# Expert-pair loops of a macaron MoE block written out as straight-line code, with expert and tile numbers loaded 32 at a time

## What was changed

The hardware loops of TensorE, ScalarE and VectorE over the rounds become Python loops, so that every pair is written out. Pair numbers, and with them the values that semaphores are waited for, are then constants. The numbers of experts and tiles are loaded 32 at a time, when the first of the 32 is used: at the first pair of a stage, and again at the 32nd, for each of the three engines at its own place in the program. The instructions of a pair that compute are the same.

```diff
--- before.py
+++ after.py
@@ -34,6 +34,7 @@
 GROUP, PIECE = 8, 2
 GROUP_DONE = 16 * 2 * (GROUP // PIECE)
 PEELED = 4
+CHUNK = 32
 TURN_ROUNDS = (ST - 4 - PEELED) // UNROLL
 ROUNDS = (NPAIR - 3 - PEELED) // UNROLL
 
@@ -536,13 +537,12 @@
 
                 def gate_up(j, u, e):
 
-                    due = pe.lower_val(j + (base + 1))
                     for k in range(KD):
                         mm = pe.matmul(bank[2 + u][:, 0:2 * I], xsT[:, u, k, :], w_gu[:, bass.ds(e, 1), k, :],
                                        start=(k == 0), stop=(k == KD - 1))
                         if k == 0:
 
-                            mm.wait_op(xsT_copied, due, "sem-ge")
+                            mm.wait_op(xsT_copied, j + base + 1, "sem-ge")
                     mm.then_inc(gu_done, 1)
 
                 def turn_hid(j, u):
@@ -551,19 +551,36 @@
 
                 def down(j, u, e):
 
-                    due = pe.lower_val(j + (base + 1))
                     pe.matmul(bank[5 + u][:, 0:D], hidT[:, u, :], w_d[:, bass.ds(e, 1), :], start=True, stop=True) \
-                        .wait_op(hidT_copied, due, "sem-ge").then_inc(y_done, 1)
+                        .wait_op(hidT_copied, j + base + 1, "sem-ge").then_inc(y_done, 1)
+
+                numbers = {}
+
+                def expert(j):
+
+                    if j not in numbers:
+                        first = j // CHUNK * CHUNK
+                        values = experts_of(first + 2, min(CHUNK, NPAIR - first))
+                        numbers.clear()
+                        numbers.update({first + n: value for n, value in enumerate(values)})
+                    return numbers[j]
+
+                recent = {}
+
+                def expert_of(j):
+
+                    recent[j] = expert(j)
+                    recent.pop(j - 3, None)
+                    return recent[j]
 
                 def pairs(at, count, turn):
 
-                    e = experts_of(at, count + 4)
                     for v in range(count):
                         turn_hid(at + v, v % 2)
                         if turn is not None:
                             turn_x(v, v % XRING, turn + 16 * (v // XRING))
-                        gate_up(at + (v + 2), v % 2, e[4 + v])
-                        down(at + v, v % 2, e[2 + v])
+                        gate_up(at + (v + 2), v % 2, expert_of(at + v + 2))
+                        down(at + v, v % 2, recent[at + v])
 
                 def shared_down(f, b):
 
@@ -577,35 +594,32 @@
 
                     pe.wait_ge(experts_in, 2 * GROUP_DONE)
                 pe.wait_ge(pairs_ready, f + 1)
-                e = experts_of(0, 4)
-
                 pe.wait_ge(sh_clipped, 2 * (f + 1))
                 warm(36)
                 turn_x(0, 0, nth(0))
-                gate_up(0, 0, e[2])
+                gate_up(0, 0, expert_of(0))
                 turn_x(1, 1, nth(1))
                 pe.wait_ge(xsT_kept, f * ST + 1)
                 turn_x(2, 2, nth(2))
-                gate_up(1, 1, e[3])
+                gate_up(1, 1, expert_of(1))
                 pe.wait_ge(xsT_kept, f * ST + 2)
                 turn_x(3, 3, nth(3))
                 pairs(0, PEELED, nth(4))
-                with pe.Fori(0, TURN_ROUNDS) as i:
+                for i in range(TURN_ROUNDS):
 
                     pe.wait_ge(experts_in, i * GROUP_DONE + 2 * GROUP_DONE)
                     pairs(i * UNROLL + PEELED, UNROLL, i * (16 * UNROLL // XRING) + nth(4 + PEELED))
-                with pe.Fori(TURN_ROUNDS, ROUNDS) as i:
+                for i in range(TURN_ROUNDS, ROUNDS):
                     pairs(i * UNROLL + PEELED, UNROLL, None)
                 last = NPAIR - 1
-                e = experts_of(last - 2, 8)
                 turn_hid(last - 2, last % 2)
-                gate_up(last, last % 2, e[4])
-                down(last - 2, last % 2, e[2])
+                gate_up(last, last % 2, expert_of(last))
+                down(last - 2, last % 2, recent[last - 2])
                 for j in range(last - 1, NPAIR):
                     turn_hid(j, j % 2)
                     if j < last:
                         shared_down(f, 0)
-                    down(j, j % 2, e[j - last + 4])
+                    down(j, j % 2, recent[j])
                 for b in range(1, 4):
                     shared_down(f, b)
 
@@ -781,10 +795,21 @@
                         t_tab[0:1, bass.ds(at, count)], engines=(mybir.EngineType.Activation,), min_val=0, max_val=ST - 1,
                         skip_runtime_bounds_check_because="a tile's number is a count of at most ST - 1 boundaries")[1]
 
+                numbers = {}
+
+                def tile(j):
+
+                    if j not in numbers:
+                        first = j // CHUNK * CHUNK
+                        values = tiles_of(first + 1, min(CHUNK, NPAIR - first))
+                        numbers.clear()
+                        numbers.update({first + n: value for n, value in enumerate(values)})
+                    return numbers[j]
+
                 def copy_x(kept, u, t):
 
                     act.wait_ge(xsT_kept, kept)
-                    nc.scalar.copy(xsT[:, u:u + 1], xsT_all[:, bass.ds(t, 1)]).then_inc(xsT_copied, 1)
+                    nc.scalar.copy(xsT[:, u:u + 1], xsT_all[:, bass.ds(tile(t), 1)]).then_inc(xsT_copied, 1)
 
                 def copy_hid(j, u):
                     act.wait_ge(hid_turned, j + (base + 1))
@@ -796,31 +821,28 @@
 
                 def pairs(at, count, keep):
 
-                    t = tiles_of(at + 4, count)
                     for v in range(count):
                         copy_hid(at + v, v % 2)
                         if keep:
                             keep_x(at + (v + 4), v % 2)
-                        copy_x(at + (f * ST + v + 4) if keep else ST * (f + 1), (v + 1) % 2, t[v])
+                        copy_x(at + (f * ST + v + 4) if keep else ST * (f + 1), (v + 1) % 2, at + v + 3)
                         silu(at + (v + 2), v % 2)
 
 
                 act.wait_ge(sh_h_ready, 2 * (f + 1))
                 act.wait_ge(pairs_ready, f + 1)
-                t = tiles_of(0, 4)
-
                 act.wait_ge(xs_turned, f * ST + 1)
                 nc.scalar.copy(xsT[:, 0], bank[0][:, 0:D].rearrange("p (k c) -> p k c", k=KD)).then_inc(xsT_copied, 1)
                 keep_x(0, 0)
                 keep_x(1, 1)
                 for j in range(2):
                     keep_x(2 + j, j)
-                    copy_x(f * ST + j + 2, 1 - j, t[2 + j])
+                    copy_x(f * ST + j + 2, 1 - j, j + 1)
                     silu(j, j)
                 pairs(0, PEELED, True)
-                with act.Fori(0, TURN_ROUNDS) as i:
+                for i in range(TURN_ROUNDS):
                     pairs(i * UNROLL + PEELED, UNROLL, True)
-                with act.Fori(TURN_ROUNDS, ROUNDS) as i:
+                for i in range(TURN_ROUNDS, ROUNDS):
                     pairs(i * UNROLL + PEELED, UNROLL, False)
                 last = NPAIR - 1
                 copy_hid(last - 2, last % 2)
@@ -1125,9 +1147,20 @@
                         t_tab[0:1, bass.ds(at, count)], engines=(mybir.EngineType.DVE,), min_val=0, max_val=ST - 1,
                         skip_runtime_bounds_check_because="a tile's number is a count of at most ST - 1 boundaries")[1]
 
-                def add_y(j, u, t, first=False):
-
-                    y_t = y_all[:, bass.ds(t, 1), :].rearrange("p a d -> p (a d)")
+                numbers = {}
+
+                def tile(j):
+
+                    if j not in numbers:
+                        first = j // CHUNK * CHUNK
+                        values = tiles_of(first + 1, min(CHUNK, NPAIR - first))
+                        numbers.clear()
+                        numbers.update({first + n: value for n, value in enumerate(values)})
+                    return numbers[j]
+
+                def add_y(j, u, first=False):
+
+                    y_t = y_all[:, bass.ds(tile(j), 1), :].rearrange("p a d -> p (a d)")
                     if not first:
                         dve.wait_ge(y_added, j + base)
                     dve.wait_ge(y_done, j + (base + 1))
@@ -1140,22 +1173,20 @@
 
                 def pairs(at, count, first=False):
 
-                    t = tiles_of(at, count + 4)
                     for v in range(count):
                         clip(at + (v + 2), v % 2)
-                        add_y(at + v, v % 2, t[1 + v], first and v == 0)
+                        add_y(at + v, v % 2, first and v == 0)
                         gate(at + (v + 2), v % 2)
 
                 pairs(0, PEELED, f == 0)
-                with dve.Fori(0, ROUNDS) as i:
+                for i in range(ROUNDS):
                     pairs(i * UNROLL + PEELED, UNROLL)
                 last = NPAIR - 1
-                t = tiles_of(last - 2, 4)
                 clip(last, last % 2)
-                add_y(last - 2, last % 2, t[1])
+                add_y(last - 2, last % 2)
                 gate(last, last % 2)
```

(4 more changed lines are left out.)

## The computation

```python
def _clamped_swiglu(x, wg, wu, wd):
    g = jnp.clip(x @ wg.T, -ALPHA, ALPHA)
    u = jnp.clip(x @ wu.T, -ALPHA, ALPHA)
    return jax.nn.silu(g) * u @ wd.T
...
scores = jnp.sqrt(jax.nn.softplus(logits))
_, idx = jax.lax.top_k(scores + expert_bias, K)
topv = jnp.take_along_axis(scores, idx, axis=1)
topv = topv / (topv.sum(axis=-1, keepdims=True) + 1e-20)
...
def body(acc, xs):
    wg, wu, wd, p = xs
    return (acc + p[:, None] * _clamped_swiglu(flat, wg, wu, wd), None)
out, _ = jax.lax.scan(body, jnp.zeros_like(flat), (gate_w, up_w, down_w, probs.T))
out = out + _clamped_swiglu(flat, shared_gate_w, shared_up_w, shared_down_w)
...
x = x + 0.5 * _L0_ffn_ref(_layernorm(x, axis=-1), ...)
x = x + _L0_attn_ref(_layernorm(x, axis=-1), ...)
x = x + 0.5 * _L0_ffn_ref(_layernorm(x, axis=-1), ...)
```

## Where the time went without the edit

| | |
|---|---|
| median of three runs | 459.33 us (459.21 to 460.51) |
| profiled execution | 459.63 us, span 457.9 us |
| busy share: TensorE, VectorE, ScalarE, GpSimd | 84%, 66%, 44%, 40% |
| chain that ended last, by engine | TensorE 66%, VectorE 17%, issue 5%, ScalarE 5%, DMA 4% |
| chain, by line | L541 24%, L555 12%, L550 4% |
| first stage: first L541 to last | 47.5 to about 151 us |
| second stage: first L541 to last | about 325 to 429 us |

### One profiled run, no edit

How to read it: one execution, slowest core, us unless ns; L and a number is a source line. 1 busy time by engine, 2 the same in 40 slices (tenths; PEclk the granted TensorE clock), 3 DMA queues, 4 the chain that set the end, 5 groups by cost and what they waited for, 6 DMA issues and landing times.

```text
span 457.9 us, 8063 instructions
## 1 busy us (share of the span) xinstructions
PE 383.5 (84%) x2352; PEld 299.7 (65%) x2353; DVE 304.0 (66%) x825; ACT 199.7 (44%) x586; POOL 184.8 (40%) x202
## 2 busy tenths in 40 slices
PE   6997899999999609787999999878799999999900
PEld 6686688877778408343568657747688887777700
DVE  5489566667877568986116506588676677777747
ACT  2305465655555115448423433224366665544221
POOL 4027755514666426560002000125755522656634
PEclk9899999999999957998899999988999999999965
DMA  7974495541222372000000100010232210222285
GB/s 253 405 252 155 122 308 175 181 147 46 85 87 80 109 244 87 1 0 0 0 1 0 46 1 0 2 46 3 80 89 74 80 46 18 87 80 92 92 285 175
DMA packets 25563, 46.15 MB, mean 101 GB/s; under 512 B 3648, under 2 KB 16064, under 8 KB 25536
## 3 DMA queue, kind: packets, MB, share of 16 engines
q1 hardware_dynamic: 19392, 29.03, 18.7%
q0 software_dynamic: 6144, 16.79, 11.2%
HBM read 34.27 MB, written 11.53 MB: 100 GB/s over the span
## 4 chain that ended last, share of the span: by engine, by line
PE 66%; DVE 17%; issue 5%; ACT 5%; DMA 4%; POOL 2%; SPq 0%; ACTq 0%; DVEq 0%; POOLq 0%
PE bank L541 24%; PE bank L555 12%; PE bank L656 6%; PE bank L663 5%; DVE x_tok L1176 4%; PE bank L434 4%; PE bank L550 4%; PE bank L525 3%; PE bank L635 3%; DMA arena<-y_rows 3%; DVE arena L999 2%; DVE arena L1200 2%; PE bank L455 1%; DVE bn L954 1%; DMA y_rows<-arena,y_row 1%
## 5 line engine op out<-in xcount | busy, mean ns | idle before, releaser
L541 PE MATMUL bank<-w_gu,arena 128*128 x504 | 131.1, 383 | 3.2 <-ACT arena L787 2.3
L541 PEld LDWEIGHTS bank<-w_gu,arena 128*128 128x128 f32 x504 | 85.9, 190 | 15.2 <-ACT arena L787 3.3
L389 POOL DMA_INDIRECT y_rows<-arena,y_row x64 | 62.2, 971 | 62.7 <-DVE arena L1134 60.0
L381 POOL DMA_INDIRECT arena<-n_rows,x_row x64 | 61.9, 968 | 42.7 <-PE bank L525 33.9
L1134 DVE SCALAR_TENSOR_TENSOR arena<-arena,again,bank 128x256 f32 x126 | 60.5, 480 | 25.2 <-PE bank L555 24.0
L1114 DVE TENSOR_SCALAR arena<-bank 128x256 f32<-128x256 f32 x126 | 53.5, 425 | 34.4 <-PE bank L541 32.4
L555 PE MATMUL bank<-w_d,arena 128*128 x252 | 75.4, 381 | 0.7 <-ACT arena L791 0.7
L795 ACT ACTIVATE arena<-arena 128x128 f32<-128x128 f32 x126 | 39.0, 309 | 75.4 <-DVE arena L1114 75.4
L434 PE MATMUL bank<-upper,ones 128*128 128x128 bf16 x614 | 43.9, 235 | 20.7 <-DVE var_eps L1194 15.6
L362 POOL TENSOR_TENSOR rstd<-var_eps,neg_half 128x4 f32<-128x4 f32 (+1 forms) x11 | 11.6, 1060 | 105.2 <-DVE var_eps L967 92.0
L434 PEld LDWEIGHTS bank<-upper,ones 128*128 128x128 bf16 x614 | 39.9, 106 | 21.5 <-DVE var_eps L1194 16.0
(11 more groups left out here) (154 smaller groups left out, 479.7 us busy)
## 6 DMA issues: line engine op xcount, KB each, us to landing
w_gu<-in_wgu SPq DMA_DIRECT2D x16, 512.0 KB
arena<-y_rows SPq DMA_DIRECT2D x16, 512.0 KB, 5.8
w_d<-in_wd SPq DMA_DIRECT2D x16, 256.0 KB
n_rows<-n_tok SPq DMA_DIRECT2D x4, 512.0 KB, 5.9
w_sq<-in_wsq SPq DMA_DIRECT2D x5, 256.0 KB, 2.6
x_tok<-in_x SPq DMA_DIRECT2D x2, 512.0 KB, 4.0
arena<-n_rows,x_row POOLq DMA_INDIRECT x64, 2.8
w_key<-in_wkey SPq DMA_DIRECT2D x2, 512.0 KB, 3.7
```

What stands on the lines that cost most here:

```text
L381: nc.gpsimd.indirect_dma_start(out=xs[:, s % XRING, :], out_offset=None, in_=n_dram, in_offset=bass.IndirectOffsetOnAxis(ap=x_row[:, s:s + ...
L389: nc.gpsimd.indirect_dma_start(out=y_dram, out_offset=bass.IndirectOffsetOnAxis(ap=y_row[:, s:s + 1], axis=0), in_=y_all[:, s, :], in_offs ...
L541: mm = pe.matmul(bank[2 + u][:, 0:2 * I], xsT[:, u, k, :], w_gu[:, bass.ds(e, 1), k, :], start=(k == 0), stop=(k == KD - 1))
```

## Expected

TensorE was taken to set the pace in the two expert stages. Removed round edges gave 11.5 us off and load blocks 7.5 us on, so 4.0 us faster: 455.3 us, range 451.0 to 459.5.

## On the chip

Run time went up by 15.7%.

The kernel after took 532.17 us (median of four runs, 530.63 to 533.78); the kernel before took 459.27 us beside it. The ratio is 1.157, with a 95% interval of 1.1545 to 1.1593: slower by 73 us. The profiled execution has a span of 528.9 us, against 457.9. Of the four executions of a later variant, with the tables moved, one took 1387.6 us for a reason that no trace shows, and the ratio given there leaves it out.

A forecast was written before the change was run, and what follows sets the result against it.

The forecast's parts named there:

- The loops' edges go, and a pair keeps its pace: TensorE's expert stages: all 16 round-edge idles, 9.2 us bare, counted as about 11.5 us, vanish; work inside a pair stays unchanged.
- A load costs 0.04 us a number, 1.3 us a block of 32: Register loads on three engines: 1.00 us with 12 against 0.84 with 8, so about 0.04 us each, 1.3 a block.
- Half of the blocks is hidden: Twelve load blocks on three engines: 15.4 us in series, counted half, 7.5 us, as ScalarE runs a pair ahead.
- The way to the other side: Expert stages: all twelve blocks lie in series on the chain, 15.4 less 11.5 us, giving 463.2 us; chance of slower 0.18.

## Review

### Why the prediction was wrong

The forecast was 455.3 us, faster; the time was 532.2 us. The main cause is where the new loads begin. The change reads its numbers from `first + 2` and `first + 1` of the tables, 8 and 4 bytes past a multiple of 16 bytes from the table's start, and a register load from there costs 0.21 to 0.24 us a number; the loads of 12 of the kernel before begin at multiples of 16 bytes and cost 0.07. A block of 32 numbers took 6.6 to 7.7 us in the kernel after. With the tables' contents moved so that the same blocks begin at multiples of 16 bytes, and nothing else changed, a block took 2.0 to 2.75 us, and the kernel 472.5 us instead of 532.2. The converse holds too: the kernel before, with the contents of its tables and all its loads one number later, took 510.9 us. So about 60 of the 73 us are the price of the start addresses, and 13 us those of the change as it was meant.

Point by point:

- *The loops' edges go, and a pair keeps its pace.* This step held. The 16 waits at the loops' edges, where a round of pairs begins with a load, are gone from the profile after, and between the blocks a pair without the turning of a tile takes 1.41 us there, as before. What was removed was real but small, 9.2 us of bare idle time. The 11.5 us that the prediction counted for it is not tested, since no run takes the edges out alone.
- *A load costs 0.04 us a number, 1.3 us a block of 32.* This step failed, twice. The price was taken from the difference of two edges of the loops (1.00 us with 12 numbers, 0.84 us with 8). But the loads stand in the trace with their own durations, and the two at these edges took 0.85 and 0.78 us, while a load of 8 in the first pairs took 0.6 us and one of 4 in the second stage 0.34: the two edges differed by more than four numbers. At 0.07 us a number a block of 32 is 2.2 us, not 1.3, and a load of 32 put into the kernel before took 2.1 to 2.3 us. Even that price holds only for the addresses that the kernel before used; the blocks of the change took 6.6 to 7.7 us. The prediction scaled a price over a changed argument, the place where a load starts, without a row for it.
- *Half of the blocks is hidden.* Wrong. TensorE waited in ten places for the twelve blocks; only ScalarE's second block in a stage overlaps with TensorE's. The gate and up product runs two pairs ahead of the down product, but that lead does not hide a block: while VectorE's load from 138.5 us on took 7.1 us, VectorE finished what it had begun (138.94 us) and started nothing new until 145.8 us, and TensorE waited 6.3 us for it. With blocks of 2.0 to 2.75 us the waits were still 20.2 us, in eleven places, against 11.5 us in the kernel before (9.2 at the edges, 2.3 for ScalarE's copy).
- *No term for the clock.* Behind a stall of 7 us TensorE ran at its lower level of 1.2 GHz for a stretch (granted clock 0.50 from 54.5 to 65.1 us), and four matmuls that take 0.86 us inside a round, and 1.13 us right behind a wait at 2.4 GHz, took 2.07 us. The change itself put this stall there: the kernel before loads its first numbers ahead of the 36 matmuls with which a stage begins (`warm(36)`), the kernel after between them and the first pair. Over both stages the three matmul groups of a pair (gate and up, turning of the hidden tile, down) were busy for 16.8 us longer.
- *The way to the other side.* The mechanism that it named, all twelve blocks in series on the chain, is nearly what happened (ten waits for twelve blocks), but its time, 463.2 us, used the 0.04 us a number. With the loads at multiples of 16 bytes, at 0.06 to 0.09 us a number, the kernel took 472.5 us; the other 60 us had no place in it.

The Trainium skill, page "Runtime: NRT & Kernel Launch", section "Instruction fetch mechanics", gives about 200 ns a register, even in bulk, for the register loads that it counts as the runtime's own. Here the kernel's own loads, from a table in SBUF, come near that figure where they start off a multiple of 16 bytes (0.21 to 0.24 us a number in the kernel after) and lie well below it where they start on one (0.07); for these loads the measurement decides. The same section says that a sequencer streams code and that the price of crossing a block of it is mostly hidden. The traces agree: the two queues of instructions moved 20 and 19 packets instead of 14 and 13, and the written-out pairs kept their 1.41 us.

What stays open: why the address matters, and whether the 16 bytes count from the table's start or from an address in SBUF, since no run moved a table as a whole. Nor is it settled why loads of 12 on TensorE take 1.0 to 1.07 us instead of 0.85 in some rounds without the turning of tiles.

### What to carry to other kernels

While an engine loads numbers into registers it starts nothing new (VectorE for 7.1 us from 138.5 us on), so give such a load a row of its own: read the TENSOR_LOAD records, not the gaps between matmuls. Look at the place where a load starts before its price is carried over to another one. For the int32 tables of this kernel, start loads at a multiple of 16 bytes from the table's start, which may mean padding the table or reading a few numbers that are not used. The kernel before does the latter: the odd-looking `count + 4` of TensorE and VectorE lets them load from `at`, a multiple of 4 places, although they use the numbers from `at + 2` and `at + 1` on; with all its loads one place later it took 510.9 us instead of 459.6. And in this kernel few and short loads, which three engines do at nearly the same time, cost less than large blocks at different points of the chain: with all loads at multiples of 16 bytes the blocks were still 13 us slower.

### What the runs showed of the hardware that was not expected

- A load of numbers into registers took 0.06 to 0.10 us a number from places that are a multiple of 16 bytes from the table's start (0.13 in the first load of 4 numbers on TensorE and on ScalarE), and 0.21 to 0.31 us from all others that occurred, on all three engines and for 4 to 32 numbers a load. Splitting 32 numbers into four loads of 8 changed nothing (532.8 us against 532.2).
- Four bytes in the place of the contents of two tables, each of 64 numbers, were worth 51 us of 460.
